# Alternating the attention scores of even and odd heads on TensorE

## What was changed

`scores` now takes both banks of a half. It issues the two mask products first, then for each quad the product of the even heads (rows 0 to 63, first bank) and that of the odd heads (rows 64 to 127, second bank) in turn. One semaphore step at the end replaces the two of before, and both sigmoids of a half wait for it. In the first half the transposes stand behind all scores instead of between the two parities.

```diff
             def sigmoids(h, par):
-                act.wait_ge(pe_s, 2 * h + par + 1)
+                act.wait_ge(pe_s, h + 1)
...
-            def scores(h, par, bk):
-
-                r = slice(par * D, (par + 1) * D)
-
-                mm(bank[bk][:, 0:N], apart_j[:, :], apart_i[:, :], start=True, stop=True)
+            def scores(h, banks):
+
+                for bk in banks:
+                    mm(bank[bk][:, 0:N], apart_j[:, :], apart_i[:, :], start=True, stop=True)
                 for i, t in enumerate(tiles(h)):
                     for q in range(QUADS):
                         at = t * T + q * W
-                        last = mm(bank[bk][q * PAD:(q + 1) * PAD, i * HP * W:(i + 1) * HP * W],
-                                  xff[r, t * QUADS + q, :], tT[r, :, at:at + W], start=False, stop=True,
-                                  skip_group_check=True, tile_position=(par * D, q * PAD))
+                        for par, bk in enumerate(banks):
+                            r = slice(par * D, (par + 1) * D)
+                            last = mm(bank[bk][q * PAD:(q + 1) * PAD, i * HP * W:(i + 1) * HP * W],
+                                      xff[r, t * QUADS + q, :], tT[r, :, at:at + W], start=False, stop=True,
+                                      skip_group_check=True, tile_position=(par * D, q * PAD))
                 last.then_inc(pe_s, 1)
...
-            scores(0, 0, 0)
+            scores(0, (0, 1))
             features_first(1, 6)
-            scores(0, 1, 1)
...
-            scores(1, 0, 1)
-            scores(1, 1, 6)
+            scores(1, (1, 6))
```

## What the kernel has to compute

```python
h = _L0_tok_ref(x, ...)                        # patches @ W + b, layer norm
h = h + attention(_layernorm(h), Wq, Wk, Wv, Wo)
h = h + experts(_layernorm(h), ...)            # 16 experts, the top 2 of each token

# attention, 8 heads of 64, within the 14 tokens of a sequence
qkt  = jnp.einsum('bifh,bjfh->bijh', q, k)
attn = jax.nn.sigmoid(qkt * SCALE)
wv   = jnp.einsum('bijh,bjfh->bifh', attn, v)
out  = jax.nn.relu(wv.reshape(b * s, f * h) @ Wo)
```

## The kernel as it stood

| what | value |
|---|---|
| time, median of 3 | 90.15 us (89.92 to 91.15) |
| profiled execution, span | 87.1 us |
| TensorE matmul busy | 79.1 us (91%) |
| TensorE weight load busy | 50.2 us (58%) |
| VectorE busy | 61.2 us (70%) |
| ScalarE busy | 45.9 us (53%) |
| chain that ended last | PE 78%, DVE 6%, ACT 5%, POOL 4% |
| score products (L780), of the span | 128 records, starts from 21.3 to 31.4 us |

### Its profile

One profiled execution on the slowest core, in us unless ns is written; L12 is line 12 of the kernel. 1 busy time (PEld: TensorE's weight loads), 2 busy tenths in 40 slices (PEclk: granted clock), 3 DMA queues, 4 the chain that ended last, 5 costly groups with the idle time before them and its releaser, 6 DMA issues.

```text
span 87.1 us, 1680 instructions
## 1 busy us (share of the span) xinstructions
PE 79.1 (91%) x563; PEld 50.2 (58%) x563; DVE 61.2 (70%) x222; ACT 45.9 (53%) x94; POOL 34.9 (40%) x41
## 2 busy tenths in 40 slices
PE   5999999979999998789999999999999999999600
PEld 1398698946779685677555454444646444445600
DVE  3916978996469767764996891969446969768490
ACT  6000044789586529944957657775662757552000
POOL 7922360482840072090004374532901368550050
PEclk9999999999999999999999999999999999999955
DMA  1899999100000000000000000000000000200002
GB/s 30 251 219 355 246 372 367 47 4 8 0 0 0 8 0 0 0 8 0 0 0 4 0 0 0 0 4 0 0 8 0 0 0 0 53 0 0 0 0 53
DMA packets 2695, 4.43 MB, mean 51 GB/s; under 512 B 1248, under 2 KB 2016, under 8 KB 2560
## 3 DMA queue, kind: packets, MB, share of 16 engines
q1 hardware_dynamic: 2448, 4.28, 15.9%
q10 hardware_dynamic: 240, 0.06, 0.3%
HBM read 4.11 MB, written 0.23 MB: 50 GB/s over the span
## 4 chain that ended last, share of the span: by engine, by line
PE 78%; DVE 6%; ACT 5%; POOL 4%; issue 2%; POOLq 1%; DVEq 0%
PE bank L909 17%; PE bank L888 10%; PE bank L731 8%; PE bank L889 7%; PE bank L897 7%; PE bank L715 4%; PE bank L739 3%; PE bank L726 3%; POOL rstd L222 2%; PE bank L937 2%; PE bank L769 2%; PE bank L780 2%; ACT bd L327 2%; PE bank L793 2%; PE bank L770 2%
## 5 line engine op out<-in xcount | busy, mean ns | idle before, releaser
L222 POOL TENSOR_TENSOR rstd<-var,mhalf 112x2 f32<-112x2 f32 (+1 forms) x12 | 9.7, 812 | 28.9 <-DVE var L443 28.9
L258 POOL TENSOR_TENSOR xT<-xT 128x448 f32<-128x448 f32 x12 | 13.8, 1153 | 16.7 <-DVE xT L629 16.6
L380 ACT ACTIVATE h1e<-bank,rows 128x448 f32<-128x448 f32 x25 | 14.9, 631 | 9.7 <-PE bank L889 9.6
L629 DVE SCALAR_TENSOR_TENSOR xT<-bank,rows,gbc 128x448 f32<-128x448 f32 x16 | 10.9, 682 | 8.1 <-PE bank L909 7.0
L909 PE MATMUL bank<-h1e,w_sb 128*64 128x448 f32 x64 | 15.6, 564 | 0.1
L888 PE MATMUL bank<-xs,w_hi 128*128 128x448 f32 x32 | 13.3, 414 | 0.0
L889 PE MATMUL bank<-xs,w_lo 128*128 128x448 f32 x32 | 11.7, 364 | 0.0
L387 ACT COPY gbc<-bank 128x448 f32<-128x448 f32 x16 | 8.5, 532 | 3.1 <-PE bank L897 3.1
L888 PEld LDWEIGHTS bank<-xs,w_hi 128*128 128x128 f32 x32 | 6.0, 188 | 6.3 <-issue 3.2
L897 PE MATMUL bank<-gT,sel 32*128 32x448 f32 x16 | 7.5, 466 | 0.0
L793 PE MATMUL bank<-bd,u 128*64 128x112 f32 x128 | 7.0, 262 | 0.0
(11 more groups left out here) (104 smaller groups left out, 133.1 us busy)
## 6 DMA issues: line engine op xcount, KB each, us to landing
w_raw<-in_w_dram SPq DMA_DIRECT2D x1, 1024.0 KB, 10.5
qk_w<-in_qk_dram SPq DMA_DIRECT2D x1, 512.0 KB, 7.4
vo_w<-in_vo_dram SPq DMA_DIRECT2D x1, 512.0 KB, 8.5
w_sb<-in_w_dram SPq DMA_DIRECT2D x1, 512.0 KB, 9.9
xT<-in_x_dram SPq DMA_DIRECT2D x2, 224.0 KB, 3.1
xT<-in_x_dram SPq DMA_DIRECT2D x1, 448.0 KB, 5.9
sel_raw<-in_sel_dram SPq DMA_DIRECT2D x1, 200.0 KB, 7.8
rows<-in_rows_dram SPq DMA_DIRECT2D x1, 188.0 KB, 4.5
```

The costliest lines, as they stand in the source:

```text
L222: nc.gpsimd.tensor_tensor(rstd[:, n, at], var[:, n, at], mhalf[:, at], ALU.pow).then_inc(pool_rstd, 1)
L258: nc.gpsimd.tensor_tensor(acc[:, h, :], acc[:, h, :], part[:, k % 2, :], ALU.add).then_inc(pool_acc, 1)
L380: nc.scalar.activation(h1e[:, k % 2, i, :], bank[2 - 2 * (k % 2) + i][:, 0:N], ACT.Relu, bias=b12T[:, 2 * p + i:2 * p + i + 1]).then_inc(a ...
L629: nc.vector.scalar_tensor_tensor(out=dst, in0=bank[4 + k % 2][:, 0:N], scalar=b12T[:, E + p:E + p + 1], in1=gbc[:, k % 2, :], op0=ALU.add, ...
```

## Measured

New time over old: 1.0181, so slower.

The changed kernel took 91.18 us (median of 4, 90.92 to 92.14) against 90.09 us (89.92 to 91.15) for the kernel before on the same chip. The ratio is 1.0181, with a 95% interval of 1.012 to 1.0243: slower by 1.1 us as the medians stand, by 1.6 us as the ratio has it; whether it is over 2% stays open, as the interval holds 1.02.

What follows compares the result with a forecast made beforehand. The prediction took TensorE, almost without a gap from 20.9 to 28.8 us, as the chain itself. It summed 90.15 us plus 0.55 us first-half delay, less 0.1 us for slack, to 90.6 us, range 89.6 to 91.2 us.

Steps and rivals of the forecast that it cites:

- Alternating gives nothing: Scores of either half on TensorE: alternating row halves saves no time, as weight loads run serially; 1.80 us a half stays.
- The second mask product follows in 0.21 us: Start of the scores on TensorE: the second mask product follows the first at 0.21 us instead of 0.40 us.
- The first half is 0.55 us late: First half: transposes behind all scores delay the copy of xs; first query pass ends near 25.05 instead of 24.48 us.
- the sum's only term: First half: the 0.55 us delay of the first query pass, added to 90.15 us before 0.1 us off for slack.
- The story for the other side: First half: row halves run at once, 0.9 us both parities, first query pass 0.33 us early, 89.8 us; no separate chance given.
- the scores end sooner and nothing is gained: Second half: scores end 0.2 us sooner, but ScalarE goes through xn2 and the last sigmoid waits until 32.81 us; gain nothing.

## Review

### Why the prediction was wrong

**The main cause of the slowdown is TensorE's clock in the second half.** The change made the second half's scores end 1.0 us sooner, but the next thing TensorE needs there, ScalarE's copy `oT` of the attention result, came no sooner: its transposes start 6.42 us after that half's first mask product in both kernels. Its idle time before that grew from 0.94 to 1.94 us. Its granted clock then fell from 1.00 to 0.50 at 36.8 us, stayed there until just after 40 us, and the 56 attention passes behind it took 4.56 us instead of 2.90, 1.66 us more. The kernel before had 0.25 us of waiting at the end of them, which took up some of it; the stretch from the first scores to the next transposes grew by 1.26 us. With the change in the first half alone the ratio to the kernel before was 0.9962 (0.9914 to 1.001); in the second half alone 1.0123 (1.0041 to 1.0206). With seven products of zeros put in the idle time the changed kernel came back to 0.998 (0.9941 to 1.002).

The Trainium skill says in "TensorE: Matmul & The Clock Gate", section "HAM oscillation — how this bites in real kernels", that waits between bursts of matmuls can set the array back to half rate so that the next burst starts slow. On the half rate the trace agrees: 4.56 us against 2.90 for the same passes. In two things it differs, and there the measurement decides: the waits of that section's example are for DMA and some 3 to 5 us long, while here 1.94 us came before the fall, and the next burst started at the full clock and lost it 0.7 us in (36.11 to 36.8 us).

Point by point:

- *Alternating gives nothing, because the scores are bound by their weight loads one after another, 1.80 us a half.* Wrong: 1.01 us for both parities. I had read 28 ns a pass (0.90 us for 32) as the cost of a weight load and taken the attention's 52 ns with twice the columns as proof. But the kernel before already showed its loads overlapping: each is recorded at 107 ns, and 32 of them lie in 0.73 us, 23 ns each. The 0.90 us also held 0.17 us behind the last load, which a longer burst pays once. With both mask products first and all even heads' passes ahead of all odd heads', 64 passes took 1.33 us, not 1.80, with 1.16 us of loads, 18 ns each; alternated, the 64 loads took 0.83 us, 13 ns each. Of the 0.79 us won in a half, 0.47 thus come from one burst in place of two (0.17 from the time behind the last load, 0.30 from closer loads; why they are closer is not shown) and 0.32 from the alternation. "TensorEngine Tiling (Array Packing)" of the Trainium skill, "Key Properties", states that different tiles can load weights and multiply in parallel and that a change of tiling mode drains the array; the 13 ns against 18 with the order alone changed agree with the first.
- *The second mask product follows in 0.21 us.* Right: both together took 0.60 us, 0.61 was forecast.
- *The first half is 0.55 us late, since the transposes stand behind all scores and TensorE waits for `xs`, VectorE's copy of their result.* The wait was there: TensorE idled 0.88 us for `xs`. Its size hung on the 1.80 us of scores. With 1.01 the first query pass came 0.08 us sooner (3.46 us against 3.54), so the sum's only term was wrong in size and sign. The story for the other side, row halves at once and 0.33 us won, had the direction right (alternated loads come closer together) but was too large by 0.25 us: the alternated scores took 1.01 us and not 0.9, and from the end of the copy to that of the first query pass 0.59 us went by (25.16 - 24.57), not 0.45.
- *Second half: the scores end sooner and nothing is gained, since ScalarE's way goes through xn2.* Right as far as it went, and this is where the real miss lies: the saved time was put at nothing, and I did not ask what TensorE does with it. I had counted 0.2 us of it; it was 1.0 us, and it became idle time ahead of a dense burst, 1.94 us in all, behind which the half clock cost 1.66 us on the attention passes. The granted clock stood nowhere in the sum, since it was 1.00 in the whole stretch that the sum deals with.

The forecast of 90.6 us thus had the right direction for a wrong reason: its delay of 0.55 us does not exist, and the measured one, two to three times as large (1.1 to 1.6 us), was not in it. That the sign came out is luck. At 91.18 us the time stands at the very edge of the range of 89.6 to 91.2, and by the ratio beyond it (1.0181 x 90.15 is 91.8 us). The two profiles' spans differ by 2.0 us; 0.76 us of this lie ahead of the first scores, in a part that the change leaves alone and whose end varied from 20.94 to 22.07 us over the profiles of kernels with the same beginning. Of the 0.76 us, 0.65 had arisen by the first query products of the first half (16.81 against 16.16 us), 0.52 of it in twelve passes just ahead of them that ran at half rate for longer. It is not an effect of the change.

What stays open: how much idle time the clock bears. In the profiled executions it held after 0.94 us in two kernels and after 0.88 us in the first half of all five that have the transposes behind all scores; it fell after 1.94 us in two, after 1.62 in the one without alternation, and after 1.38 in the kernel before with the seven products of zeros. The last of these gaps stood at another place of the kernel than the others. The length of a gap may not be all that decides: two other executions of the kernel without alternation and the three others of the filled kernel before had mean clocks of 0.992 to 0.997, which by that figure leave no room for a fall of 3 us; their gaps were not profiled. Where a limit lies, or whether it is a fixed one, was not tried.

### What to carry to other kernels

Before shortening TensorE's work, ask which wait follows it. If that wait is for another engine's chain, the saved time becomes idle time, and the granted clock can fall for the next burst; then faster products make a slower kernel. Put up the idle times and the granted clock of the stretch beside the busy time, and look for other work that can stand in the gap, sized so that it ends before the awaited data arrive: the same seven products brought the changed kernel from 1.0181 to 0.998 of the kernel before, and put the kernel before itself, where they ran on past that time, at 1.02. And do not read a per-pass cost from one short burst: the time behind its last weight load (0.17 us of 0.90 here) is in it.

### What the runs showed of the hardware

- Products on alternating row halves and four column positions ran at 1.01 us for 64 passes of 64x32 weights and 112 columns, against 1.33 us with all of one row half first: 13 ns a weight load against 18.
- TensorE's granted clock fell from 2.4 to 1.2 GHz for about 3 us in four profiled executions, after idle times of 1.38 to 1.94 us, although it was busy before and after; the fall came 0.7 us after the next burst had begun in the changed kernel (36.11 to 36.8 us), and some 2 us after it in the kernel before with seven products of zeros put in (40.62 to near 42.5 us).
- A VectorE product of two operands in SBUF (112x128, 0.29 us) took 1.49 us when the first of two GpSimd subtractions (1.41 us together) had started 0.06 us ahead of it; started 0.14 us ahead of the same GpSimd work it kept its 0.29. The Trainium skill, "SBUF — State Buffer", section "SBUF: two separate sides", describes a port pair that the two engines lock against each other for a whole instruction; the 1.49 us, as long as both subtractions, agree.
